# A feed-forward's inner layer with tokens on the partitions, its halves turned by DMA

### Which function is being tuned?

```python
    def _L0_ffn_ref(x, w_up, w_down):
        EPS = 1e-08
        def _ternary_linear(x, w):
            alpha = jnp.mean(jnp.abs(w))
            w_t = jnp.sign(w) * (jnp.abs(w) > 0.5 * alpha).astype(w.dtype)
            w_q = w + jax.lax.stop_gradient(w_t - w)
            d = x.shape[-1]
            rms = jnp.sqrt(jnp.sum(x * x, axis=-1, keepdims=True)) / jnp.sqrt(jnp.asarray(d, x.dtype))
            x_norm = x / (rms + EPS)
            return jnp.einsum('bsd,fd->bsf', x_norm, w_q)
        h = jax.nn.gelu(_ternary_linear(x, w_up), approximate=False)      # 512 -> 2048
        return _ternary_linear(h, w_down)                                 # 2048 -> 512
...
    x = x + jnp.tanh(g_xattn[0]) * _L0_xattn_ref(_layernorm(x, axis=-1), ctx_1024, L0_xattn_W, L0_xattn_b)
    x = x + jnp.tanh(g_ffn[0]) * _L0_ffn_ref(_layernorm(x, axis=-1), L0_ffn_w_up, L0_ffn_w_down)
    x = x + jnp.tanh(g_xattn[1]) * _L1_xattn_ref(_layernorm(x, axis=-1), ctx_1024, mask_BxS2_bf0, ...)
    x = x + jnp.tanh(g_ffn[1]) * _L1_ffn_ref(_layernorm(x, axis=-1), ...)
```

### Which lines change?

The inner layer is made one tile of 128 tokens and one chunk of 512 features at a time (`up(g, s)`, 16 slots as before): the tokens' activations are the stationary operand and the weights the moving one. ScalarE writes the high half into `hn` and GpSimd the low half; the queue of SyncE turns each half of each tile into `ht` by a DMA transpose (`turn_ht`), eight of them a group. ScalarE's Square sums its chunk by itself, and VectorE adds four sums a token, in two halves of the group; `acc`, GpSimd's adds and TensorE's `squares` go. `down` of a tile starts when that tile is turned, at slot 8 in place of 16, and the tiles of the 4-bit feed-forward start at slots 2, 9, 16, 23 in place of 2, 11, 21, 30.

```diff
-SLOT_DOWN = KF
-SLOT_SQ, SLOT_MS = KF + 2, KF + 3
-SLOT_DOWN2 = [KF + 4 * (t + 1) for t in range(TILES)]
+CHUNKS = F // D
+UP_SLOTS = TILES * CHUNKS
+SLOT_DOWN = 2 * CHUNKS
+SLOT_MS = {UP_SLOTS // 2 + 2: 0, UP_SLOTS + 2: 1}
+SLOT_DOWN2 = [SLOT_DOWN + CHUNKS * (t + 1) for t in range(TILES)]
...
-TILE_AT = (2, 11, 21, 30)
+TILE_AT = (2, 9, 16, 23)
...
-POST_AT = {TILE_AT[t] + (12 if t < TILES - 1 else 7): t for t in range(TILES)}
+POST_AT = {TILE_AT[t] + (10 if t < TILES - 1 else 7): t for t in range(TILES)}
...
+POOL_MS = {UP_SLOTS // 2 + 2: 0, UP_SLOTS: 1}
+HT_AFTER = {3: 0, 4: 1, 6: 2, 8: 3}
...
-        ht = [region[:, i * half:(i + 1) * half].rearrange("p (f t) -> p f t", f=KF) for i in range(2)]
+        hn = [f16_at(i * 2 * F, 2, F) for i in range(2)]
+        ht = [f16_at(half + i * 2 * F, 2, F).rearrange("p a (f t) -> p a f t", f=KF) for i in range(2)]
...
+            def turn_ht(g, t):
+                done = ("ht_even", "ht_odd")[t % 2]
+                for i, made in enumerate(("hh", "hl")):
+                    want(sp, made, g, CHUNKS * (t + 1))
+                    sp.sem_inc(sm["sp_passed"])
+                    if t >= 2 and i == 0:
+                        want(sp, "dn", g, t - 1)
+                        sp.sem_inc(sm["sp_passed"])
+                    sp.dma_start_transpose(ht[i][:, t % 2], hn[i][:, t % 2]).then_inc(sg[done], 16)
...
+            def turns(g, g1, g2):
                 for h in range(2):
                     turn_x(g, h)
+                if g1 is not None:
+                    turn_ht(g1, 0)
                 turn_h(g, 0)
+                if g1 is not None:
+                    turn_ht(g1, 1)
+                    turn_ht(g1, 2)
                 turn_h(g, 1)
+                if g1 is not None:
+                    turn_ht(g1, 3)
                 store(g, 0)
                 turn_h(g, 2)
...
-                for f in range(KF):
-                    want(pool, "hh", g, f + 1)
-                    eng.tensor_tensor(ht[1][:, f, :], g32[:, f % 2, :], ht[0][:, f, :], ALU.subtract).then_inc(sg["hl"], 1)
-                    if f:
-                        want(pool, "sq", g, f)
-                        want(pool, "acc", g, f)
-                        eng.tensor_tensor(acc[:, :], acc[:, :], sq[:, :], ALU.add).then_inc(sg["acc"], 1)
-                want(pool, "ms", g)
-                eng.tensor_tensor(rms[:, :], ms[:, :], powers[:, 1, :], ALU.pow).then_inc(sg["rms"], 1)
+                for s in range(UP_SLOTS):
+                    t, n = divmod(s, CHUNKS)
+                    ns = slice(n * D, (n + 1) * D)
+                    want(pool, "hh", g, s + 1)
+                    if t >= 2 and n == 0:
+                        want_ht(pool, g, t - 2)
+                    eng.tensor_tensor(hn[1][:, t % 2, ns], g32[:, s % 2, :], hn[0][:, t % 2, ns],
+                                      ALU.subtract).then_inc(sg["hl"], 1)
+                    if s + 1 in POOL_MS:
+                        a = POOL_MS[s + 1]
+                        want(pool, "ms", g, a + 1)
+                        ts = slice(2 * a, 2 * a + 2)
+                        eng.tensor_tensor(rms[:, ts], ms[:, ts], powers[:, 1, ts], ALU.pow).then_inc(sg["rms"], 1)
...
+            def up(g, s):
+                t, n = divmod(s, CHUNKS)
+                want(act, "up", g, s + 1)
+                if s >= 2:
+                    want(act, "hl", g, s - 1)
+                eng.activation(g32[:, s % 2, :], bank[s % 2][:, :], ACT.Gelu).then_inc(sg["g32"], 1)
+                if t >= 2 and n == 0:
+                    want_ht(act, g, t - 2)
+                eng.activation(hn[0][:, t % 2, n * D:(n + 1) * D], bank[s % 2][:, :], ACT.Gelu).then_inc(sg["hh"], 1)
+                want(act, "g32", g, s + 1)
+                eng.activation(sq[:, :], g32[:, s % 2, :], ACT.Square,
+                               accum_out=ssq[:, t, n:n + 1]).then_inc(sg["sq"], 1)
...
+            def mean_square(g, a):
+                ts = slice(2 * a, 2 * a + 2)
+                want(dve, "sq", g, UP_SLOTS // 2 * (a + 1))
+                done(eng.tensor_reduce(ms[:, ts], ssq[:, ts, :], AX.X, ALU.add))
+                settle()
+                eng.tensor_scalar(ms[:, ts], ms[:, ts], 1.0 / F, None, ALU.mult).then_inc(sg["ms"], 1)
...
+                product(bank[s % 2][:, :], [(xt[i][:, k, ts], w_up[:, k, n * D:(n + 1) * D]) for k in range(KD)
                                             for i in range(2)]).then_inc(sg["up"], 1)
...
                 if q == 0:
-                    want(pe, "hl", g)
+                    want_ht(pe, g, t)
...
-                        last = mm(bank[2 + t % 2][:, :], ht[i][:, f, t * P:(t + 1) * P], w_dn[:, f, :],
+                        last = mm(bank[2 + t % 2][:, :], ht[i][:, t % 2, f, :], w_dn[:, f, :],
...
-                    if s < SLOT_DOWN:
-                        if s not in UP_AT.values():
-                            up(g, s)
-                    elif s < SLOT_DOWN + 4 * TILES:
+                    if s < UP_SLOTS and s not in UP_AT.values():
+                        up(g, s)
+                    if SLOT_DOWN <= s < SLOT_DOWN + 4 * TILES:
                         down(g, *divmod(s - SLOT_DOWN, 4), s4 is None)
```

More of the change, by code:

```diff
@@ L72 @@
 PREP_AT = {s: PREPS[len(PREPS) * s // PREP_SLOTS:len(PREPS) * (s + 1) // PREP_SLOTS] for s in range(PREP_SLOTS)}
+POOL_MS = {UP_SLOTS // 2 + 2: 0, UP_SLOTS: 1}
+HT_AFTER = {3: 0, 4: 1, 6: 2, 8: 3}
 WT_DONE = 2 * PIECES * TILES * 16
-DVE_STEPS = 138
+DVE_STEPS = 143
 RADD = bass.bass_isa.ReduceOp.add
@@ L126, in build, with f16_at @@
         half = KF * T
-        ht = [region[:, i * half:(i + 1) * half].rearrange("p (f t) -> p f t", f=KF) for i in range(2)]
+        def f16_at(at, *dims):
+            return region[:, at:at + dims[0] * dims[1]].rearrange("p (a b) -> p a b", a=dims[0])
+        hn = [f16_at(i * 2 * F, 2, F) for i in range(2)]
+        ht = [f16_at(half + i * 2 * F, 2, F).rearrange("p a (f t) -> p a f t", f=KF) for i in range(2)]
         stage_w = region[:, :].bitcast(F32)
@@ L157, in build @@
         ms, rms, rr2 = (cols(n, TILES) for n in ("ms", "rms", "rr2"))
+        ssq = sb("ssq", [P, TILES, CHUNKS], F32)
         ve2, sdev = sb("ve2", [P, 2, TILES], F32), sb("sdev", [P, 2, TILES], F32)
@@ L198, in build @@
                    sc1=4, nm1=4, ex1=4, p1t=4, p1h=4, p1l=4, o1=4, x1=4,
-                   up=16, g32=16, hh=16, hl=16, sq=15, acc=16, ssq=1, ms=1, rms=1, dn=4, x2=4,
+                   up=16, g32=16, hh=16, hl=16, sq=16, ms=2, rms=2, ht_even=64, ht_odd=64, dn=4, x2=4,
                    qp=4, q32=4, qh=4, ql=4, sc3=16, nm3=16, p3=16, p3t=16, p3h=16,
@@ L217, in tile1_at, with want_ht @@
             return START1.index(n - lag) if n - lag in START1 else None
+        def want_ht(eng, g, t):
+            want(eng, ("ht_even", "ht_odd")[t % 2], g, 32 * (t // 2 + 1))
         def want(eng, name, g, k=None):
@@ L293, in _ @@
                     turn(m - 2)
+                if m in HT_AFTER:
+                    turn_ht(0, HT_AFTER[m])
             want(sp, "x2", 0)
@@ L314, in store @@
                 sp.dma_start(out_g_ap[g, b], x3[:, 2 * b:2 * b + 2, :]).then_inc(sg["stored"], 16)
-            def fp4_turns(g, g1):
+            def turns(g, g1, g2):
                 for h in range(2):
                     turn_x(g, h)
+                if g1 is not None:
+                    turn_ht(g1, 0)
                 turn_h(g, 0)
+                if g1 is not None:
+                    turn_ht(g1, 1)
+                    turn_ht(g1, 2)
                 turn_h(g, 1)
+                if g1 is not None:
+                    turn_ht(g1, 3)
                 store(g, 0)
                 turn_h(g, 2)
-                if g1 is not None:
-                    want(sp, "x2", g1 - 1)
-                    load_x(g1)
+                if g2 is not None:
+                    want(sp, "x2", g1)
+                    load_x(g2)
                 turn_h(g, 3)
@@ L329, in _ @@
             with sp.Fori(0, GROUPS - 2) as g:
-                fp4_turns(g, g + 2)
-            fp4_turns(GROUPS - 2, None)
-            fp4_turns(GROUPS - 1, None)
+                turns(g, g + 1, g + 2)
+            turns(GROUPS - 2, GROUPS - 1, None)
+            turns(GROUPS - 1, None, None)
             want(sp, "stored", GROUPS - 1)
@@ L512, in phase_b @@
                 for s in range(SLOTS):
-                    if s < KF:
-                        up(g, s, s4 is None)
+                    if s < UP_SLOTS:
+                        up(g, s)
                     if s == SLOT_T3:
@@ L718, in stage1, with root_scale @@
                     x_lo(2, g, t)
[L720 to L724, removed]
-                settle()
-                done(eng.reciprocal(rr2[:, :], rr2[:, :]))
+            def mean_square(g, a):
+                ts = slice(2 * a, 2 * a + 2)
+                want(dve, "sq", g, UP_SLOTS // 2 * (a + 1))
+                done(eng.tensor_reduce(ms[:, ts], ssq[:, ts, :], AX.X, ALU.add))
+                settle()
```

(39 more changed lines are left out.)

### Where does the old version spend its time?

The page is one execution under the profiler, slowest core; times in us unless marked ns, Lnnn a source line. Parts: engine busy times, 40 slices in busy tenths (PEclk is TensorE's granted clock), DMA queues, the critical chain, the costliest instruction groups (busy, mean ns, idle before and its releaser), DMA issues.

```text
span 1964.8 us, 24465 instructions
## 1 busy us (share of the span) xinstructions
PE 1389.0 (71%) x8184; PEld 709.4 (36%) x8184; DVE 1591.1 (81%) x2429; ACT 679.0 (35%) x1977; POOL 427.6 (22%) x309
## 2 busy tenths in 40 slices
PE   4145436769786797679776978778767986697654
PEld 3121113424362345334442436234533453243321
DVE  6989997886877787868788788778787888787796
ACT  3113104541273316341454126421734154314310
POOL 1109400071004400260016100440026002510000
PEclk8567767989998899889998999889988999799887
DMA  9262340001200110001000120011000200001002
GB/s 337 107 192 65 97 129 31 1 11 22 59 9 11 22 43 24 9 14 52 26 6 7 21 66 2 11 22 43 24 12 11 54 23 6 17 24 31 7 16 53
DMA packets 135208, 84.42 MB, mean 43 GB/s; under 512 B 102650, under 2 KB 119546, under 8 KB 132502
## 3 DMA queue, kind: packets, MB, share of 16 engines
q1 hardware_dynamic: 135062, 82.61, 15.0%
HBM read 49.04 MB, written 8.39 MB: 29 GB/s over the span
## 4 chain that ended last, share of the span: by engine, by line
issue 44%; DVE 36%; PE 14%; ACT 2%; POOL 2%; DMA 1%; POOLq 0%; DVEq 0%; ACTq 0%; SPq 0%
PE bank L1052 12%; DVE amax L789 4%; DVE pair L798 4%; DVE hid L794 3%; PE bank L1147 2%; DVE pair L806 2%; DVE th L842 2%; DVE pair L808 1%; DVE ex L743 1%; DVE pair L819 1%; ACT region L493 1%; DMA hqt<-pair 1%; DVE hid L846 1%; DVE xb L794 1%; DVE pair L813 1%
## 5 line engine op out<-in xcount | busy, mean ns | idle before, releaser
L1052 PE MATMUL bank<-xt,w_up 128*128 128x512 f16 x1024 | 261.9, 407 | 62.9 <-ACT region L451 47.5
L1052 PE MATMUL bank<-w_gate,xqt 128*128 128x512 bf16 x512 | 152.7, 427 | 204.0 <-DVE th L842 159.3
L1147 PE MATMUL bank<-w_dn,region 128*128 128x512 fp8e4 x1024 | 235.1, 385 | 41.3 <-issue 34.8
L466 ACT ACTIVATE th<-bank,half_cg 128x512 f32<-128x512 f32 x128 | 87.9, 686 | 487.0 <-PE bank L1052 487.0
L381 POOL TENSOR_TENSOR region<-g,region 128x512 f16<-128x512 f32 x128 | 178.0, 1393 | 184.0 <-ACT region L451 176.9
L842 DVE SCALAR_TENSOR_TENSOR th<-th,bank 128x512 f32<-128x512 f32 x128 | 87.5, 683 | 148.6 <-ACT th L466 148.6
L385 POOL TENSOR_TENSOR acc<-acc,sq 128x512 f32<-128x512 f32 x120 | 195.8, 1632 | 0.0
L1052 PEld LDWEIGHTS bank<-xt,w_up 128*128 128x128 fp8e4 x1024 | 104.9, 105 | 213.0 <-issue 121.0
L493 ACT ACTIVATE region<-bank,nm 128x77 f32<-128x77 f32 x512 | 160.8, 349 | 54.1 <-DVE nm L888 54.1
L1052 PE MATMUL bank<-w_down,hqt 128*128 128x512 bf16 x512 | 131.0, 414 | 59.7 <-DMA hqt<-pair 59.7
L1147 PEld LDWEIGHTS bank<-w_dn,region 128*128 128x128 f16 x1024 | 101.2, 100 | 165.7 <-issue 50.5
(11 more groups left out here) (209 smaller groups left out, 2713.1 us busy)
## 6 DMA issues: line engine op xcount, KB each, us to landing
xin<-in_x SPq DMA_DIRECT2D x16, 512.0 KB, 3.9
out_x<-x SPq DMA_DIRECT2D x16, 512.0 KB, 2.8
region<-in_w_up_t SPq DMA_DIRECT2D x1, 4096.0 KB, 13.3
hid<-in_gate_w SPq DMA_DIRECT2D x4, 1024.0 KB, 4.7
x<-in_gate_w SPq DMA_DIRECT2D x4, 1024.0 KB, 4.8
hid<-in_up_w SPq DMA_DIRECT2D x4, 1024.0 KB, 4.8
x<-in_up_w SPq DMA_DIRECT2D x4, 1024.0 KB, 4.8
hid<-in_down_w SPq DMA_DIRECT2D x4, 1024.0 KB, 5.9
```

The source lines that it names most:

```text
L466: eng.activation(th[:, u % 2, :], bank[4][:, :], ACT.Tanh, scale=half_cg[:, :]).then_inc(sg["th"], 1)
L1052: last = mm(out, lhs, rhs, start=(n == 0), stop=(n == len(pairs) - 1))
L1147: last = mm(bank[2 + t % 2][:, :], ht[i][:, f, t * P:(t + 1) * P], w_dn[:, f, :], start=(f == 0 and i == 0), stop=(f == KF - 1 and i == 1))
```

### How fast was the old version?

| | |
|---|---|
| time, median of 3 (lowest, highest) | 1964.47 us (1952.07, 1965.97) |
| profiled execution, its span | 1966.61 us, 1964.8 us |
| busy: TensorE, VectorE | 1389.0 us (71%), 1591.1 us (81%) |
| busy: ScalarE, GpSimd | 679.0 us (35%), 427.6 us (22%) |
| mean granted clock of TensorE | 0.877 of full speed |
| chain that ended last | issue 44%, VectorE 36%, TensorE 14% |
| largest GpSimd groups | L385 (adding squares) 195.8 us, L381 (low half) 178.0 us |

### What happened to the run time?

The kernel now needs 3.8% less time.

The kernel after takes 1887.34 us (1882.1 to 1888.98), against 1964.38 us for the kernel before on the same chips: a ratio of 0.9616, with a 95% interval from 0.9573 to 0.966. That is 77 us faster, a little outside the forecast range of 1895 to 1972, on its fast side.

What follows compares the result with a forecast made beforehand. No engine is full where the change acts; VectorE sets the pace. Gains of 7 and 1.5 us less 3.5 us lost make 5 us a group, 37 us over seven and a half groups: about 1928 us; predicted 1930, range 1895 to 1972.

Steps and rivals of the forecast that it cites:

- That GpSimd's adds stretch VectorE: Tile 0's quantisation: GpSimd at VectorE's side costs about 9.5 us, some 0.45 us for each us of GpSimd.
- That of 13 us lost to GpSimd in tile 0 and just before it 6 would stay: Tile 0's quantisation and just before it: loss to GpSimd 13 us now, 6 us after the change, 7 us gained.
- The first group counted as half a group: Whole run: the net gain of 5 us a group was counted over some seven and a half groups, worth 37 us.
- 2 us a group lost net by the down products among tile 1's quarters, the turns and the mean square: Each group: 3.5 us lost to turns, down products among tile 1's quarters and first mean square; squares and root save 1.5 us.
- That the turns behind tile 0's codes could hold up three engines: DMA queue: second tile's turns land 13 us behind tile 0's codes; a group loses 10 us, not 3.5; about 1975 us.
- The period was misread: Each group's period was taken as about 194 us, the change acting in its second half.

### Why the prediction had the cause right and the size wrong

The main cause of the gain is that GpSimd no longer adds up the squares: its adds made VectorE's operations longer. The kernel before with the adds alone taken out (and so with most of the squares left out of the sum) took 1902.86 us, 63 us less than before; the kernel after with adds of the same size given back was only 0.2% faster than before (0.9981). VectorE's busy time moved with them: 1591.1 us before, 1520.9 us without the adds, 1524.7 us after, 1586.4 us with the adds back. ScalarE waited for the adds too, and TensorE's clock moved, but these would reach VectorE through its idle time: with the adds taken out, 8.1 of the 9.4 us by which VectorE's stretch of a group fell are busy time.

In what follows a tile's quantisation is VectorE's work on the hidden values of 128 tokens, from their maximum by blocks to their 4-bit codes; the hidden values of a tile are made in four quarters. VectorE's stretch of a group runs from its first operation on xb (the input of the 4-bit feed-forward) to the maximum of tile 3.

- **That GpSimd's adds stretch VectorE: right.** In tile 0's quantisation an operation of 0.23 us took 1.19 us beside GpSimd. The Trainium skill says in "SBUF — State Buffer", section "Who interferes with whom", that VectorE and GpSimd share one pair of ports as an exclusive lock, which a VectorE operation takes in a 2-port mode or when it reads two inputs from SBUF, while `tensor_reduce` never contends on this chip. This trace agrees: the maximum over 2048 elements takes 3.70 us beside GpSimd and 3.67 us without it, and the product of hid and its scales 3.14 us beside it and 2.29 us without it.
- **That of 13 us lost to GpSimd in tile 0 and just before it 6 would stay: too much.** The step that failed is the size of this term: the forecast took 7 us a group as gained up to the end of tile 0. It measured 10.57 us: from the first operation on xb to tile 1's first quarter VectorE took 50.12 us before and 39.55 us after. With the adds alone taken out of the kernel before it took 41.34 us, so 8.8 us are the adds'. The forecast priced GpSimd by its busy time, at 0.45 us for each us, and gave no rows for the 6 us. After the change only two of VectorE's operations in tile 0 are hit, by 1.66 us together; ahead of tile 0 the two operations on xb still take 2.93 us (1.26 us in the two tiles that GpSimd leaves alone) and the first operation on their codes 1.48 us (0.69 us). That is an estimate of some 4 us in place of 6, and of 14 in place of 13 before (10.57 us less the 0.8 us by which tile 0's quarters shrank, and these 4 us). What of GpSimd's work falls on the maximum, on VectorE's waits or on the quarters read from PSUM (0.69 us an operation in both kernels) costs nothing. Before, GpSimd was busy through nearly the whole quantisation, so that nearly each operation that can be hit was.
- **The first group counted as half a group: the second term mis-sized.** The sum took seven and a half groups at 5 us. Seven groups run their feed-forward beside a 4-bit one, so half a group, 2.5 us, is left for the first, whose stretch also holds the preparing of weights. That stretch gained 17.4 us (248.2 to 230.8 us), where a group of the loop gained 9.6. With the adds alone taken out it gained 12.5 us. VectorE is busy there for 169.63 of 182 us, GpSimd for 71.65 us, half of which are the adds (36.69 us after), so that what VectorE gets back there, 15.1 us of its busy time, goes nearly whole to the time. The busy times, before:

```profile
142.00:324.00 182.00, 81.13 (x296) 33.31 (x296) 169.63 (x162) 29.49 (x54) 71.65 (x34) 0.72 0.32 90
```

  and after:

```profile
142.00:306.00 164.00, 73.56 (x288) 31.77 (x288) 154.55 (x168) 30.41 (x68) 36.69 (x20) 0.70 0.52 126
```

- **2 us a group lost net by the down products among tile 1's quarters, the turns and the mean square: 1.0 us measured, and not there.** From tile 1's first quarter to tile 3's maximum VectorE took 71.10 us before and 70.74 us after: tile 1's quarters grew by 0.6 us and tile 2's by 1.3 us, and tile 3's shrank by 0.8 us and tile 2's quantisation by 1.3 us. The subtractions that moved into tile 1's quantisation made two operations there longer, by 1.8 us, which the forecast did not price; its whole stretch is no longer than before (16.88 and 17.06 us), as the mean square stands elsewhere now. What was lost lies in the rest of the period, which holds the attentions: 91.1 us after, 89.9 us before, in the mean of six; its cause stays open (the granted clock there was 0.95 after and 0.96 before). So a period gained 9.6 us in place of 5.
- **That the turns behind tile 0's codes could hold up three engines: the mechanism is there, and the slots just miss it.** The forecast had the second tile's turns land 13 us behind the codes. The chain of waits after the change leads from tile 0's codes through the queue to tile 1's down product, 9.9 us later, and TensorE waits 0.50 us for it:

```profile
1025.10 1.93 SPq L336
...
1027.22 3.63 SPq L308
...
1030.96 3.88 DMA region<-region
...
1034.97 1.89 PE bank L1183 x8
```

  With the down products and tiles put back into their old slots and the mean squares behind tile 1, the same turn held ScalarE for 12.58 us and VectorE for 8.99 us, and the kernel took 1937.57 us (0.9899 of before); with the turn put ahead of the codes in the queue it took 1911.22 us (0.9725).
- **The period was misread**, as 194 us; it is 211.4 us. The sum did not use it.

The whole adds up: 17.4 us in the first stretch, 57.3 us in the loop's six periods and 10.1 us from there to the end make 84.8 us, where the profiled spans differ by 84.5 us (the median times by 77 us). Against the forecast's 37 us, some 32 us of the difference lie in the seven later groups and some 15 us in the first stretch. Order, layout and turns together add some 12 us (0.6%) to the 63 us of the adds. How these are shared among them was not taken apart: in the new layout the slots of after (with the mean squares' places) are worth some 21 us over the best old order that was run, and the new layout with that old order is 0.5% slower than the old layout without the adds, a difference whose intervals just overlap.

### What carries over to other kernels?

Price an engine that shares a path with the bottleneck by the operations of the bottleneck that it meets, not by its busy time: four of GpSimd's subtractions cost VectorE 1.7 us in a tile's quantisation where they met two of its operations, while GpSimd, busy nearly all through such a tile, cost 9.5 us. Look for stretches where the bottleneck is never idle, such as a first group with the preparing of weights, and count them apart from the loop. In a queue that works in order, ask of each entry which engine waits for the one behind it.

### What did the runs show that had not been expected?

GpSimd is slowed as well. In tile 0's quantisation after the change a subtraction took 1.16 us, but 3.26 us where it started 0.04 us behind VectorE's product of hid and its scales, which took its 2.29 us (start, us, operation):

```profile
812.83 1.16 POOL L418 TENSOR_TENSOR region<-g,region 128x512 f16<-128x512 f32 x1 [0.65 <-ACT region L491]
...
816.15 2.29 DVE L834 TENSOR_TENSOR hid<-hid,sr 128x2048 f32<-128x2048 f32 x1
816.19 3.26 POOL L418 TENSOR_TENSOR region<-g,region 128x512 f16<-128x512 f32 x1 [2.21 <-ACT region L491]
```

The queue of SyncE is held by each turn of 128 x 2048 two-byte elements for about 1.9 us before the next is issued, and the turn lands some 4 us after its issue, so that two turns behind another one could be used 8.5 us (846.25 - 837.75, with the old slots and the mean squares behind tile 1) to 9.9 us (after) later than the codes that are turned first were ready.
